# Cosine attention and causal tiles with 32-row score matmuls and three-bank exponentials

### What is the reference?

```python
x = x + _L0_attn_a_ref(...)   # feature-map attention
x = x + _L0_ffn_ref(...)      # prototype mixture
x = x + _L0_attn_b_ref(...)   # cosine attention, gated
x = x + _L0_ffn_ref(...)
x = x + _L1_attn_a_ref(...)   # causal linear attention
x = x + _L1_ffn_ref(...)      # mixture of experts
x = x + _L1_attn_b_ref(...)   # softmax attention with rotary columns
x = x + _L1_ffn_ref(...)

# cosine attention
Qn = Q / jnp.maximum(jnp.linalg.norm(Q, axis=-1, keepdims=True), EPS)
Kn = K / jnp.maximum(jnp.linalg.norm(K, axis=-1, keepdims=True), EPS)
scores = jnp.einsum('bhqd,bhkd->bhqk', Qn, Kn) / jnp.sqrt(jnp.float32(dk))
attn = jax.nn.softmax(scores, axis=-1)
head_outs = jnp.einsum('bhqk,bhkd->bhqd', attn, V)

# causal linear attention, q and k already elu(.) + 1
S = S + kt[..., :, None] * vt[..., None, :]
z = z + kt
num = jnp.einsum('bhi,bhij->bhj', qt, S)
den = jnp.sum(qt * z, axis=-1, keepdims=True)
```

### What was edited?

Score matmuls of both stages take queries and keys of one head from 32 partitions of KQ, so Qz, its clearing and its DMAs are gone. In the cosine attention, scores go to three banks at a time (six in turn), one exponential covers three banks (the last covers one), and its results go to a ring of 12 tiles in place of probs. The weighted sums use 9 columns of vaug per head directly instead of a 32-column copy; bank 6 is cleared once. The loops of the cosine attention and of the causal tiles are unrolled. In the causal tiles the four heads of a group now go to four different banks, and the order of amask follows.

```diff
-        Qz = BIG[:, H * T:2 * H * T].rearrange("p (h t) -> p h t", h=H)
+        BTILES = 3
+        PRING = 4 * BTILES
+        BGROUPS = -(-HG * HG * NC * NT // BTILES)
+        pring = big_words(64, PRING, CT)
...
-            def spread_queries(n):
-
-                sp.wait_ge(qz_clear, 1)
-                with sp.Fori(0, NC) as c:
-                    sp.wait_ge(kq_ready, c * 4 + (16 * n + 4))
-                    for j in range(HG):
-                        rows = slice(32 * j, 32 * j + 32)
-                        sp.dma_start(Qz[rows, j:H:HG, bass.ds(c * CT, CT)],
-                                     KQ[rows, :, 0, bass.ds(c * CT, CT)]).then_inc(qz_ready, 16)
...
-            def attend(n, keys, queries):
-
-                U = 2 * NT
-
-                def scores(g, qc, i, u):
-
-
-                    pe.wait_ge(exp_done, i * U + (U * HG * NC * n + u + (0 if u >= 3 else (1, 1, -1)[u])))
-                    for j in range(2):
-                        head = 2 * (u % 2) + j
-                        mm = pe.matmul(ps[2 * (u % 3) + j], keys(g, head, u // 2), queries(g, head, qc), start=True, stop=True)
-                    mm.then_inc(scores_ready, 1)
...
-                        for j in range(HG):
-                            mm = pe.matmul(ps[6][32 * j:32 * j + 32, :], vgrp[:, kt, j, :], probs[:, kt % 2, j, :],
-                                           start=(kt == 0), stop=(kt == NT - 1))
-                        mm.then_inc(pv_done, 1)
...
+            def attend_cos():
+                def block_scores(a):
+
+                    if a >= 2:
+                        pe.wait_ge(bexp_ready, a - 1)
+                    for n in range(BTILES * a, min(BTILES * (a + 1), HG * HG * NC * NT)):
+                        v, j = n // HG, n % HG
+                        g, qc, kt = v // (NC * NT), v // NT % NC, v % NT
+                        rows = slice(32 * j, 32 * j + 32)
+                        mm = pe.matmul(ps[n % (2 * BTILES)], KQ[rows, g, 1, kt * P:(kt + 1) * P],
+                                       KQ[rows, g, 0, qc * CT:(qc + 1) * CT], start=True, stop=True)
+                    mm.then_inc(bscore_psum, 1)
+
+                def weigh(v):
+                    i, kt = v // NT, v % NT
+                    pe.wait_ge(bexp_ready, (HG * v + HG - 1) // BTILES + 1)
+                    if kt == 0 and i > 0:
+                        pe.wait_ge(bsum_copied, i)
+                    for j in range(HG):
+                        mm = pe.matmul(ps[6][32 * j:32 * j + VW, :], vaug[:, kt, i // NC * HG + j, :],
+                                       pring[:, (HG * v + j) % PRING, :], start=(kt == 0), stop=(kt == NT - 1))
+                    mm.then_inc(bsum_psum, 1)
+                    if kt == 3 and i > 0:
+                        sums_transposed(i - 1)
+
+                def sums_transposed(i):
+                    pe.wait_ge(bsum_copied, i + 1)
+                    if i > 0:
+                        pe.wait_ge(boT_taken, i)
+                    for b in range(4):
+                        mm = pe.transpose(ps[7][:, b * P:(b + 1) * P], osb[:, b * P:(b + 1) * P], ident[:, :])
+                    mm.then_inc(boT_psum, 1)
+
+                block_scores(0)
+                block_scores(1)
+                v = 0
+                for a in range(BGROUPS):
+                    if a + 2 < BGROUPS:
+                        block_scores(a + 2)
+                    if (HG * v + HG - 1) // BTILES == a:
+                        weigh(v)
+                        v += 1
+                sums_transposed(HG * NC - 1)
...
-            pe.wait_ge(qz_ready, 16 * HG * NC)
-            pe.wait_ge(os_clear, 2)
-            attend(0, lambda g, j, kt: KQ[:, bass.ds(g, 1), 1, kt * P:(kt + 1) * P].rearrange("p a t -> p (a t)"),
-                   lambda g, j, qc: Qz[:, bass.ds(g * HG + j, 1), bass.ds(qc * CT, CT)].rearrange("p a t -> p (a t)"))
+            pe.wait_ge(v_ready, NC)
+            pe.wait_ge(bsums_clear, 1)
+            attend_cos()
...
-                here = bass.ds(t * P, P)
+                here = slice(t * P, (t + 1) * P)
                 pe.wait_ge(amask_ready, t + 1)
-                for h in range(H):
-                    g, j = h // HG, h % HG
-                    mm = pe.matmul(ps[g][:, j * P:(j + 1) * P], KQ[:, g, 1, here], Qz[:, h, here], start=True, stop=True)
+                for g in range(HG):
+                    for j in range(HG):
+                        rows = slice(32 * j, 32 * j + 32)
+                        mm = pe.matmul(ps[j][:, g * P:(g + 1) * P], KQ[rows, g, 1, here], KQ[rows, g, 0, here],
+                                       start=True, stop=True)
                 mm.then_inc(cs_psum, 1)
...
-                        mm = pe.matmul(ps[7][32 * j:32 * j + 32, cols], v_pad[:, b, h, :], amask[:, b, h, :],
+                        mm = pe.matmul(ps[7][32 * j:32 * j + 32, cols], v_pad[:, b, h, :], amask[:, b, j * HG + g, :],
...
-            with pe.Fori(0, NT // 2 - 1) as i:
-                for b in range(2):
-                    tile_scores(i * 2 + (b + 1))
-                    tile_out(i * 2 + b, b)
-            tile_scores(NT - 1)
-            tile_out(NT - 2, 0)
-            tile_out(NT - 1, 1)
+            for t in range(NT):
+                if t + 1 < NT:
+                    tile_scores(t + 1)
+                tile_out(t, t % 2)
...
-            def attend(n, scale):
-                with act.Fori(0, HG) as g:
-                    for qc in range(NC):
-                        i = g * NC + qc
-                        for kt in range(NT):
-
-                            act.wait_ge(pv_done, i * NT + (NT * HG * NC * n + kt + 1))
-                            for half in range(2):
-                                u = 2 * kt + half
-                                act.wait_ge(scores_ready, i * (2 * NT) + (2 * NT * HG * NC * n + u + 1))
-                                act.activation(probs[:, kt % 2, 2 * half:2 * half + 2, :],
-                                               banks[:, 2 * (u % 3):2 * (u % 3) + 2, :], ACT.Exp, scale=scale).then_inc(exp_done, 1)
...
+            def attend_cos():
+                for a in range(BGROUPS):
+                    first = BTILES * a
+                    n = min(BTILES, HG * HG * NC * NT - first)
+                    act.wait_ge(bscore_psum, a + 1)
+                    if first >= PRING:
+                        act.wait_ge(bsum_psum, (first + n - 1 - PRING) // HG + 1)
+                    half = BTILES * (a % 2)
+                    act.activation(pring[:, first % PRING:first % PRING + n, :], banks[:, half:half + n, :], ACT.Exp,
+                                   scale=1.0 / (S_COS * S_COS * DH ** 0.5)).then_inc(bexp_ready, 1)
+
+            attend_cos()
...
+            dve.memset(ps[6], 0.0).then_inc(bsums_clear, 1)
+
+            def attend_cos():
+                for i in range(HG * NC):
+                    dve.wait_ge(bsum_psum, NT * (i + 1))
+                    if i > 0:
+                        dve.wait_ge(boT_psum, i)
+                    dve.tensor_copy(osb, ps[6]).then_inc(bsum_copied, 1)
+                    dve.wait_ge(boT_psum, i + 1)
+                    if i > 0:
+                        dve.wait_ge(boT_taken, i)
+                    o = ps[7].rearrange("p (b j w) -> p b j w", b=4, j=HG)
+                    oden4 = oden[:, :].rearrange("p (b j) -> p b j", b=4)
+                    steps.done(dve.reciprocal(oden4, o[:, :, :, DH]))
+                    dve.tensor_tensor(OT[:, 1 + i, :, :].rearrange("p b (j d) -> p b j d", d=DH), o[:, :, :, 0:DH],
+                                      col(oden4, DH), ALU.mult).then_inc(boT_taken, 1)
+                dve.wait_ge(boT_taken, HG * NC)
```

More of the change, by code:

```diff
@@ L160, in hybrid_kernel @@
         RK = BIG[:, H * T:2 * H * T].rearrange("p (h t) -> p h t", h=H)
-        vgrp = W4K[:, 0:4, :].rearrange("p a (t h w) -> p (a t) h w", h=HG, w=32)
         osb = W4K[:, 4, :]
@@ L308, in hybrid_kernel @@
         wb_in, wc_in, wr_in, wm_in = sem("wb_in"), sem("wc_in"), sem("wr_in"), sem("wm_in")
-        qz_clear = sem("qz_clear")
         gate_psum = sem("gate_psum")
@@ L314, in hybrid_kernel @@
         kq_ready = sem("kq_ready")
-        qz_ready = sem("qz_ready")
+        bsums_clear = sem("bsums_clear")
+        bscore_psum = sem("bscore_psum")
+        bexp_ready = sem("bexp_ready")
+        bsum_psum = sem("bsum_psum")
+        bsum_copied = sem("bsum_copied")
+        boT_psum = sem("boT_psum")
+        boT_taken = sem("boT_taken")
         gmean_ready = sem("gmean_ready")
@@ L320, in hybrid_kernel @@
         wo_ready = sem("wo_ready")
-        vgrp_ready = sem("vgrp_ready")
         v_ready = sem("v_ready")
[L323 to L329, removed]
         cmin_ready = sem("cmin_ready")
@@ L451, in _ @@
                 sp.dma_start(dst[:, :], A[name].partition_broadcast(P)).then_inc(wr_in, 16)
-            spread_queries(0)
             sp.wait_ge(var_ready, 4)
@@ L455, in _ @@
```

(66 more changed lines are left out.)

### What did one profiled run look like?

How to read it: one execution, slowest core, us unless ns; L and a number is a source line. 1 busy time by engine, 2 the same in 40 slices (tenths; PEclk the granted TensorE clock), 3 DMA queues, 4 the chain that set the end, 5 groups by cost and what they waited for, 6 DMA issues and landing times.

```text
span 2385.1 us, 35477 instructions
## 1 busy us (share of the span) xinstructions
PE 1965.6 (82%) x12872; PEld 868.1 (36%) x12872; DVE 1361.3 (57%) x2425; ACT 1404.5 (59%) x2010; POOL 82.5 (3%) x88
## 2 busy tenths in 40 slices
PE   4779579999999976596187668999999999997168
PEld 3476422222222255464165532222222222223146
DVE  5546710000000075366787778888888888863888
ACT  0004479999999932312065644777777777775046
POOL 3000000000000000013100000000000000000300
PEclk8769789999999987697598899999999999998589
DMA  1000000000000000101000000000000000001000
GB/s 46 0 14 0 18 18 0 0 0 0 0 0 0 0 5 0 35 0 36 0 1 5 1 0 1 1 1 1 1 1 1 1 1 1 1 1 36 0 1 18
DMA packets 15099, 14.78 MB, mean 6 GB/s; under 512 B 2496, under 2 KB 13088, under 8 KB 15008
## 3 DMA queue, kind: packets, MB, share of 16 engines
q1 hardware_dynamic: 15008, 13.56, 2.3%
HBM read 8.25 MB, written 1.05 MB: 4 GB/s over the span
## 4 chain that ended last, share of the span: by engine, by line
PE 62%; DVE 16%; ACT 10%; issue 9%; DMA 1%; ACTq 0%; DVEq 0%; SPq 0%
PE banks L957 10%; PE banks L911 10%; PE banks L919 8%; ACT probs L1157 6%; PE banks L663 5%; PE banks L640 5%; DVE W4K L1834 3%; PE banks L1016 3%; PE banks L612 2%; PE banks L1000 2%; DVE xn L1301 2%; DVE cnt L1700 1%; PE banks L784 1%; PE banks L563 1%; PE banks L1054 1%
## 5 line engine op out<-in xcount | busy, mean ns | idle before, releaser
L1834 DVE TENSOR_REDUCE W4K<-banks 128x1 f32<-128x1024 f32 x512 | 601.4, 1218 | 111.8 <-PE banks L919 111.8
L1260 ACT ACTIVATE probs<-banks 128x512 f32<-128x512 f32 x1024 | 530.1, 602 | 227.1 <-PE banks L911 225.2
L1157 ACT ACTIVATE probs<-banks 128x1024 f32<-128x1024 f32 x512 | 495.5, 1021 | 31.5 <-PE banks L663 16.3
L919 PE MATMUL banks<-BIG 128*128 128x512 f16 x1024 | 383.6, 381 | 23.0 <-DVE W4K L1834 21.6
L911 PE MATMUL banks<-BIG 128*128 128x512 f16 x1024 | 384.7, 382 | 6.5 <-ACT probs L1260 6.5
L640 PE MATMUL banks<-BIG 128*128 x1024 | 269.3, 383 | 9.0 <-DMA BIG<-BIG 5.0
L663 PE MATMUL banks<-probs,W4K 128*32 128x512 f32 x2048 | 272.7, 605 | 2.4 <-ACT probs L1157 2.4
L957 PE MATMUL banks<-probs,vaug 128*9 128x512 f32 x2048 | 267.7, 595 | 0.1
L911 PEld LDWEIGHTS banks<-BIG 128*128 128x128 f16 x1024 | 98.0, 97 | 304.7 <-ACT probs L1260 234.8
L1536 DVE COPY W4K<-banks 128x512 f32<-128x512 f32 x16 | 11.1, 692 | 303.2 <-PE banks L663 303.2
L640 PEld LDWEIGHTS banks<-BIG 128*128 x1024 | 88.6, 101 | 233.0 <-ACT probs L1157 134.2
(11 more groups left out here) (294 smaller groups left out, 2131.0 us busy)
## 6 DMA issues: line engine op xcount, KB each, us to landing
BIG<-BIG SPq DMA_DIRECT2D x32, 128.0 KB, 2.5
BIG<-in_m_w SPq DMA_DIRECT2D x2, 1024.0 KB, 5.8
BIG<-W4K SPq DMA_DIRECT2D x64, 1.0 KB
out<-X SPq DMA_DIRECT2D x1, 1024.0 KB, 5.1
a_proj<-in_a_proj SPq DMA_DIRECT2D x16, 1.0 KB
BIG<-in_f_B SPq DMA_DIRECT2D x1, 256.0 KB, 2.8
BIG<-in_f_A SPq DMA_DIRECT2D x1, 256.0 KB, 3.0
a_proj<-in_r_wr SPq DMA_DIRECT2D x1, 256.0 KB, 2.7
```

What stands on the lines that cost most here:

```text
L919: mm = pe.matmul(ps[4 + 2 * (slot % 2) + k % 2], RQ[:, h, q:q + P], RK[:, h, k * CT:(k + 1) * CT], start=True, stop=True)
L1157: act.activation(probs[:, kt % 2, 2 * half:2 * half + 2, :], banks[:, 2 * (u % 3):2 * (u % 3) + 2, :], ACT.Exp, scale=scale).then_inc(exp_ ...
L1260: act.activation(probs[:, v % 2, j, :], ps[n % 3], ACT.Exp, scale=1.0 / (S_ROT * S_ROT * (DH + RD) ** 0.5)).then_inc(rexp_ready, 1)
L1834: dve.tensor_reduce(mhalf[:, a, u:u + 1], banks[:, two:two + 2, :].rearrange("p b k -> p (b k)"), AX, ALU.max).then_inc(slot_taken, 1)
```

### How fast was the old version?

| what | value |
|---|---|
| median of the runs | 2386.2 us |
| profiled execution, its own time | 2386.87 us |
| its span | 2385.1 us |
| TensorE busy | 1965.6 us (82%) |
| VectorE busy | 1361.3 us (57%) |
| ScalarE busy | 1404.5 us (59%) |
| chain that ended last | TensorE 62%, VectorE 16%, ScalarE 10%, issue 9%, DMA 1% |
| cosine attention | 316.3 to about 838 us |
| causal tiles | 1000.5 to about 1092 us |
| rotary attention, main part | about 1407 to 2160 us |

### Did it help?

New time over old: 0.9583, so faster.

The kernel with the change takes 2286.74 us (median of four runs, 2286.1 to 2287.9) against 2386.61 us before: a ratio of 0.9583, 95% interval 0.9566 to 0.9600, about 100 us less. The profiled execution has a span of 2286.0 us against 2385.1 us.

A forecast was written before the change was run, and what follows sets the result against it. TensorE was taken to bound the cosine attention, with ScalarE nearly full. From 2386 us the terms took 47 (cosine attention), 6 (query waits) and 11 (causal tiles), giving 2322 us, 8 times in 10 between 2303 and 2355 us.

The forecast's parts named there:

- the cosine attention's term: Cosine attention: the stage should end near 475 us, 47 us less, with 342 three-bank exponentials taking 465 to 479 us.
- the repeat time of a three-bank exponential: Cosine attention, ScalarE: an exponential of three banks repeats every 1.36 us without gaps, 1.40 us with half the overlap.
- the causal tiles' term: Causal tiles: 16 score matmuls of a tile take half of 2.06 us; 16 tiles give some 11 us.
- the clearing of Qz: GpSimd's clearing of Qz at the kernel's start: the prediction gave its removal no term.
- TensorE sets the pace before: Cosine attention before the change: TensorE, busy 515.94 of 521.70 us, sets the pace; ScalarE is busy 493.95 us.
- score matmuls in different row groups run side by side: Cosine attention: 32-row score matmuls overlap; a group of three needs about 0.4 us, 1.2 us with its weighted sums.
- the caution: Cosine attention: counting only half the 84 ns overlap between exponentials, so 1.40 us per three banks instead of 1.36 us.
- The sum: Whole kernel: 2386 - 47 - 6 - 11, or 2322 us.
- the rival without overlap of the row groups: TensorE keeps its work; only the gaps between chunks and the query wait go: about 2365 us; no chance of its own.
- the wait for the spread queries: Before the scores of both stages: the wait for the queries' DMAs and handovers goes, about 3 us each, 6 us.
- The strongest rival to slower: Cosine attention: TensorE's clock grant falls to half, its work takes about 730 us, kernel near 2580 us; slower overall 0.05.

### Why the direction was right and the size too small

Forecast were 2322 us, 64 us less than before, within 2303 to 2355 us; measured were 2286.74 us against 2386.61 us, 100 us less, below the range. The mechanism was right; what failed is the size of the cosine attention's term, above all the repeat time of a three-bank exponential, then the size of the causal tiles' term, and a term put at nothing, the clearing of Qz.

The main cause of the gain is that score matmuls on different groups of 32 partitions run at the same time, which took TensorE out of the pace of the cosine attention. With the score matmuls of that stage put back on 128 partitions, and all else kept, the kernel took 2335.76 us, 49.0 us more. With all of them on one and the same group of 32 partitions, three of them took 0.82 us, like three of 128 rows, and not 0.39 us: what shortens the three together is that they lie on different groups, not their size. The Trainium skill, "TensorEngine Tiling (Array Packing)", section "Key Properties", says that different tiles of the array can load weights and multiply in parallel; the trace agrees, with three 512-column matmuls inside 0.39 us.

Point by point:

- That TensorE sets the pace before, and that score matmuls in different row groups run side by side, was right. Estimated were 0.4 us for three score matmuls, measured 0.39 us; TensorE was busy 1.13 us for each group of three (387.25 us / 342) and the stage fell to ScalarE's pace, with ScalarE busy 458.99 of 461.23 us.
- That three-bank exponentials repeat every 1.36 to 1.40 us, so that the stage lasts near 475 us, 47 us less, was right in mechanism and mis-sized, and it is the largest part of the miss. The stage fell from 523.3 to 461.2 us, 62.1 us less. The overlap between neighbours had been read from one-bank exponentials as 602 - 518 = 84 ns, but those waited for TensorE now and then, so 518 ns was no repeat of a saturated ScalarE; half of even that overlap was then given away for caution. Saturated, the engine repeats two banks every 917 ns and three every 1342 ns (459.0 us / 342): 425 ns for a bank and about 67 ns for an instruction. By these, one bank would repeat every 492 ns, an estimate, and the overlap would be 110 ns. 342 exponentials need 459 us. Of the 14 us between 475 and 461.2 us, 10 are the caution (465 us at 1.36 us each), 6 the 18 ns by which 1.36 us was too long, and the 2 us in which ScalarE was not busy go the other way.
- The sum took the stage's new length from ScalarE's work and did not say which part of the change gives what; only the rival without overlap of the row groups, at about 2365 us, left some 15 us (2386 - 6 - 2365) for the gaps between chunks. With both parts undone, two banks and 128 rows, the stage took 507.3 us and not 523.3, close to those 15 us: 16.0 us came with the unrolled loops, the ring of 12 tiles and the 9-column weights together. From there the row groups gave 36.4 us (2331.65 to 2295.21 us) and the third bank 8.5 us more (2295.21 to 2286.74 us). The third bank alone, with 128-row scores, gave nothing (2335.76 against 2331.65 us): there TensorE set the pace, and fewer, wider instructions on ScalarE did not help.
- That the wait for the spread queries goes, about 3 us in each stage and 6 us in all, came near by two misses that partly cancel. From the end of ScalarE's last copy into KQ to the first score it was 5.43 us before and 3.31 us after in the cosine stage, 5.18 and 0.05 us in the causal one: 2.1 and 5.1 us, 7.2 us together. In the cosine stage TensorE now waits 2.88 us for VectorE's new clearing of bank 6, which only the weighted sums need.
- Half of 2.06 us in each of the 16 causal tiles, some 11 us, was mis-sized; the stretch gave 18.0 us. The scores of a tile fell to 0.40 us, not to half. With the causal scores back on 128 partitions in the unrolled loop the kernel took 2294.71 us, 8.0 us more, and the 16 matmuls took 1.07 us; the other 10 us come with the unrolling, which the prediction did not count at all. In the kernel before itself, the one late tile outside the loop took 1.07 us for its scores, where its neighbour inside took 1.46 us.
- The clearing of Qz by GpSimd was put at nothing, without a reason. It held VectorE for 9.4 us at a point where TensorE and ScalarE wait for the first layer norm. With a clearing of the same size put back the kernel took 2296.89 us, 10.2 us more. The Trainium skill, "SBUF — State Buffer", section "SBUF: two separate sides", says that GpSimd and VectorE's two-port operations share a pair of ports as an exclusive lock, for the whole instruction. The trace fits: the tensor_scalar at 11.09 us ended with the clearing, while the statistics and the tensor_tensor operations before it, which ran during the same clearing, took 3.19 us and 0.18 to 0.19 us, as in the kernel without it. That the tensor_scalar ran in a two-port mode is not shown, and whether the two operations behind it were held by the ports or only queued behind it isn't either.
- The strongest rival to slower was that TensorE's clock falls to half in the cosine stage. It did not come about in the change (0.99 over the stage). It did for a while in the run with all scores on the same 32 partitions, where the grant was 0.50 from 304 to 380 us; from 310 to 380 us it completed 22 exponentials fewer than the run with 128 rows (26 against 48), and it ended 33.3 us behind it.

The miss adds up, in us: 15.1 in the cosine attention (62.1 against 47), 10 at the start and in the first layers (9.0 by the first projection), 7 in the causal tiles, 1 in the waits, about 3 between the cosine and the causal tiles beside the query wait, and -1.7 behind them. The 3 us were seen only in the two traces: between the two stages three of the four projections of 24 matmuls took 4.28 to 5.03 us where all four had taken 5.49 us, at a mean grant of 0.76 to 0.77 against 0.74 to 0.75 in the two stretches compared. Whether the spread of the queries or something else moved the clock there was not tested.

### What carries over to other kernels?

When the contraction is short and the operands already lie in 32-partition groups, issue neighbouring matmuls to different groups (and, as here, different PSUM banks), rather than padding with zeros to 128 rows; here the same short matmuls on one group gained nothing and, for 76 us, came with half the clock. Find first which engine sets the pace, and take the cost of one more instruction from a stretch in which its engine never waits (ScalarE here 67 ns an instruction and 425 ns a bank); a mean length, or a repeat in a stage that another engine paces, misleads. Make the first matmuls of a stage wait only for what they need: here they waited 2.88 us for a clearing that only later ones use. Look at what an idle engine does while the first chain of the kernel runs: 13.75 us of clearing, needed 300 us later, cost 10 us.

### What did the runs show of the hardware that was not expected?

- Exponentials on a saturated ScalarE are recorded longer than they cost: 1714 ns each for a repeat of 1342 ns with three banks, 1451 ns for 917 ns with two. Where TensorE set the pace, a two-bank one started every 0.97 us and was recorded at 1021 ns.
- The granted clock of a stage can hang on how its matmuls are laid: with the same number of matmuls of the same length, it was 1.00 from 310 to 380 us with 128-row scores and 0.50 with all scores on one 32-row group, TensorE being busy 69.70 and 70.00 of the 70 us.
- 16 matmuls of 128 columns on 128 rows, with register operations among them inside a loop, took 1.45 to 2.22 us; outside the loop, in the same kernel, and unrolled they took 1.07 us, and on four row groups 0.40 us.
